# Combine stage of a decoder layer: the shift of the norms is made on VectorE instead of GpSimd

## The edit

GpSimd's two small operations in each of the 19 passes (the negation of the means, the product with the reciprocal root) go away. Right behind the reciprocal VectorE waits for its result and makes the shift in one operation, (mean times -1) times reciprocal root. The operation signals the semaphore on which ScalarE's norms waited before. Nothing else is moved.

```diff
             dve.reciprocal(mrs[p][:, lo:hi], mve[p][:, lo:hi]).then_inc(g_ve.of(q), 1)
-
-        def pool_negate_means(q):
-            lo, hi = halves(q)
-            pool.wait_ge(*g_mv(q))
-            pool.tensor_scalar(mmv[q % 2][:, lo:hi, 0], mmv[q % 2][:, lo:hi, 0], -1.0, None, ALU.mult).then_inc(g_nm.of(q), 1)
-
-        def pool_rescale_last(q):
-            lo, hi = halves(q)
-            p = q % 2
-            pool.wait_ge(*g_nm(q))
-            pool.wait_ge(*g_ve(q))
-            pool.tensor_tensor(nmr_m[p][:, lo:hi], mmv[p][:, lo:hi, 0], mrs[p][:, lo:hi], ALU.mult).then_inc(g_rs.of(q), 1)
+            dve.wait_ge(*g_ve(q))
+            dve.scalar_tensor_tensor(out=nmr_m[p][:, lo:hi], in0=mmv[p][:, lo:hi, 0], scalar=-1.0, in1=mrs[p][:, lo:hi],
+                                     op0=ALU.mult, op1=ALU.mult).then_inc(g_rs.of(q), 1)
...
                 dve_rescale_last(q - 1)
-            if q >= 1:
-                pool_rescale_last(q - 1)
...
                 pool_affine(q - 2)
-            if q < NS + 3:
-                pool_negate_means(q)
```

## What the kernel has to compute

```python
def layernorm(x, g, b, eps=1e-05):
    m = x.mean(-1, keepdims=True)
    v = ((x - m) ** 2).mean(-1, keepdims=True)
    return (x - m) * jax.lax.rsqrt(v + eps) * g + b
...
    moe = jnp.einsum('ebsd,bse->bsd', y, w)
    return layernorm(h + moe, g2, b2)
...
x = _layernorm(x + ffn(x), axis=-1)
```

## Baseline

| what | before |
|---|---|
| median of three runs | 1142.26 us |
| the profiled execution: its own time, its span | 1148.33 us, 1147.0 us |
| busy over the whole span: PE, DVE, ACT, POOL | 86%, 73%, 61%, 75% |
| end of the expert blocks, first combine work on GpSimd | 1055.35 us, 1064.08 us |
| starts of GpSimd's product in the middle of the stage | 1091.54, 1095.71, 1099.86, 1104.01, 1108.17 us |
| starts of VectorE's first mix operation, middle of the stage | 1091.17, 1095.32, 1099.48, 1103.64, 1107.79 us |
| last norm of the last step | 1142.99 us, 1.65 us long |

### Profiler output for the unedited kernel

The page is one execution under the profiler, slowest core; times in us unless marked ns, Lnnn a source line. Parts: engine busy times, 40 slices in busy tenths (PEclk is TensorE's granted clock), DMA queues, the critical chain, the costliest instruction groups (busy, mean ns, idle before and its releaser), DMA issues.

```text
span 1147.0 us, 49004 instructions
## 1 busy us (share of the span) xinstructions
PE 990.6 (86%) x19213; PEld 756.0 (66%) x19213; DVE 840.1 (73%) x2356; ACT 696.6 (61%) x1629; POOL 856.7 (75%) x830
## 2 busy tenths in 40 slices
PE   5888888878999999988989999869898999998552
PEld 2555555555666666665666666659898899998341
DVE  7667777687888888788787888746565677775685
ACT  2455555657666665655555655446766677776476
POOL 2677777776876766888887888876777777776696
PEclk8888888879999999999999999858999999999786
DMA  4566332323344333343343333222332355541562
GB/s 136 154 187 172 110 103 64 103 63 95 91 112 111 107 108 103 109 115 101 102 112 94 104 101 105 76 62 62 88 85 78 105 144 149 154 117 50 165 187 89
DMA packets 153184, 125.45 MB, mean 109 GB/s; under 512 B 22123, under 2 KB 141420, under 8 KB 152924
## 3 DMA queue, kind: packets, MB, share of 16 engines
q1 hardware_dynamic: 131996, 92.36, 29.3%
q0 software_dynamic: 8416, 17.38, 4.7%
q10 hardware_dynamic: 12544, 12.59, 3.7%
HBM read 45.64 MB, written 30.95 MB: 67 GB/s over the span
## 4 chain that ended last, share of the span: by engine, by line
PE 42%; POOL 21%; issue 14%; DVE 10%; ACT 9%; DMA 2%; ACTq 1%; POOLq 0%; DVEq 0%; SPq 0%
PE bank L1324 10%; PE bank L1333 9%; POOL Plo L870 8%; POOL block_rows L887 4%; PE bank L691 3%; POOL rstd L879 3%; DVE st L975 2%; PE bank L606 2%; PE bank L557 2%; PE bank L624 2%; ACT O L828 2%; PE bank L708 2%; POOL t L1554 1%; ACT O L966 1%; PE bank L585 1%
## 5 line engine op out<-in xcount | busy, mean ns | idle before, releaser
L870 POOL TENSOR_TENSOR Plo<-P 128x1024 f16<-128x1024 f32 x192 | 363.7, 1896 | 122.1 <-ACT P L822 73.3
L1377 POOL DMA_INDIRECT expert_rows<-yo,ix x135 | 166.6, 1234 | 57.2 <-issue 34.0
L1348 ACT ACTIVATE G<-bank,we 128x128 f32<-128x128 f32 x540 | 154.5, 369 | 67.4 <-PE bank L1324 67.3
L920 DVE TENSOR_REDUCE mx<-bank 128x16 f16<-128x1024 f32 x128 | 156.6, 1223 | 28.5 <-PE bank L533 27.5
L887 POOL DMA_INDIRECT block_rows<-xs,slots x128 | 132.5, 1035 | 39.9 <-issue 31.5
L578 PEld LDWEIGHTS bank<-Vh,P 64*128 64x128 bf16 x3072 | 122.1, 94 | 60.7 <-issue 35.5
L1324 PE MATMUL bank<-hTb,we 128*128 128x128 f32 x1080 | 147.2, 280 | 8.9 <-issue 6.0
L1359 DVE COPY we<-wx 128x1156 f32 x135 | 108.1, 801 | 55.5 <-issue 46.3
L578 PE MATMUL bank<-Vh,P 64*128 64x17 f16 (+1 forms) x3072 | 140.9, 170 | 8.9 <-ACT O L966 5.5
L1333 PE MATMUL bank<-we,G 128*128 128x128 f32 x1080 | 145.1, 278 | 0.4 <-ACT G L1348 0.4
L1324 PEld LDWEIGHTS bank<-hTb,we 128*128 128x128 f32 x1080 | 134.4, 196 | 12.7 <-issue 9.1
(11 more groups left out here) (201 smaller groups left out, 2062.4 us busy)
## 6 DMA issues: line engine op xcount, KB each, us to landing
Kst<-kh SPq DMA_DIRECT2D x192, 64.0 KB
Qz<-qh SPq DMA_DIRECT2D x192, 64.0 KB
xrow<-block_rows SPq DMA_DIRECT2D x135, 65.0 KB
y_t<-expert_rows SPq DMA_DIRECT2D x16, 512.0 KB, 4.1
Kst<-kl SPq DMA_DIRECT2D x96, 64.0 KB
Qz<-ql SPq DMA_DIRECT2D x96, 64.0 KB
xs<-x SPq DMA_DIRECT2D x16, 256.0 KB, 3.1
cT<-ctxt SPq DMA_DIRECT2D x16, 256.0 KB, 3.0
```

What stands on the lines that cost most here:

```text
L870: pool.tensor_tensor(Plo[n % 3][:, :], P32[n % 3][:, :], upper(n), ALU.subtract).then_inc(f_Pl.of(n), 1)
L920: dve.tensor_reduce(columns, bank[:, S_BANK:S_BANK + 2, :].rearrange("p r (j i k) -> p r j i k", i=2, k=S), AX_X, ALU.max, negate=True).th ...
L1348: i = act.activation(G[b][:, c, :], bank[:, 2 + p, c * P:(c + 1) * P], ACT.Gelu_apprx_tanh, bias=we[b][:, B1 + c:B1 + c + 1])
L1377: pool.indirect_dma_start(ydst[:, :], bass.IndirectOffsetOnAxis(ix2[s % DEEP][:, :], 0), yo[s % DEEP][:, :], None).then_inc(b_sc.of(s), 16)
```

## Forecast, written ahead of the run

The prediction took VectorE's loop with ScalarE's root as the limit, at about 4.32 us a pass. Some +1.9 us from first to last mix and about -1.2 us at the end gave +0.7 us: 1143.0 us, range 1140.6 to 1145.2.

## Timing with the edit

New time over old: 1.0044, so close to no change.

The changed kernel takes 1145.9 us (median of 38 runs), the kernel before 1141.7 us in the runs beside it; the ratio is 1.0044, 95% interval 1.0026 to 1.0063. It is slower by 5.0 us (3.0 to 7.2) by this ratio. The time lies above the forecast of 1143.0 us and above its range, which ended at 1145.2. The ratio leaves out the few runs in a slower state; the profiled execution of the kernel before was in that state too, but its operations in the combine stage are as long as those of the changed kernel (GpSimd's affine operations 1.26 to 1.27 us, the moments 0.64 us in both). Single runs of one kernel spread over 18 to 22 us. The profiled executions of the six kernels here, which are alike ahead of the combine stage, reach its first mix anywhere between 1051.6 and 1067.4 us, while within each of them the passes in its middle agree to 0.02 us, but for a single one here and there.

The account below looks back on a forecast made before the run.

Parts of the forecast that it names:

- The step that failed: New operation in VectorE's loop: estimated 0.2 us like the reciprocal, 0.13 to the mix, leaving 0.25 us added.
- The only rival that the forecast priced: New operation costs VectorE only 0.1 us a pass, overlapped with the reciprocal; pass stays 4.16, about 1140.5 us; faster 0.09.
- GpSimd's turn gets shorter by 0.5 us, and that is not the gain: Mid-stage, GpSimd's turn falls to about 3.65 us, but VectorE's loop is nearly as long as the pass, 4.16 us.
- VectorE's loop becomes the limit and grows: Reciprocal, mix, moments, ScalarE's root, next reciprocal: some 4.07 us alone, about 4.32 with the new operation, 0.17 longer pass.
- the slack at the root: In VectorE's loop, ScalarE's root starts 0.13 us after the moments, where an idle ScalarE took 0.04.
- The middle and the start of the stage cost 1.9 us: From first to last mix some +1.9 us, short first passes and slack lost near the start included.
- lost slack: Near the start of the combine stage, about 1.1 us of slack lost, counted within the +1.9 us.
- the three short passes: The first three passes of the stage, forecast at +0.25 us each.
- The tail gives 1.2 us back: At the end, a norm starts about 0.7 us sooner and three or four hand-overs save 0.15 each: about -1.2 us.
- The sum: Whole kernel: +0.7 us, nearly nothing; chance of within 0.2% 0.77, slower by over 0.2% 0.14.

## Review

### Why the forecast of no difference was wrong: a term was missing, the wait for the GpSimd operation under way

**The main cause.** The shift, minus the mean times the reciprocal root, is the operation that the change moved to VectorE. There it reads two tensors from SBUF, the means and the reciprocals. When it comes up GpSimd is in the middle of its affine part, and the shift does not end before GpSimd's operation has ended: it takes 0.42 to 0.43 us in the middle passes and 0.72, 0.88 and 0.97 us in others, always ending 0.01 to 0.03 us behind GpSimd, where it takes 0.16 to 0.17 us when nothing is in its way. With only the means and variances moved to PSUM it took 0.16 to 0.17 us in every pass, though GpSimd was at work at the same time. The pass, one round of the stage, then fell from 4.54 to 4.26 us, and the stretch from the first mix to the last norm from 80.64 to 75.23 us (75.64 before the change). The whole time came to 0.9977 of the kernel before (0.9948 to 1.0006), in place of 1.0044 (1.0026 to 1.0063). The collision is thus the whole loss. The Trainium skill, page "SBUF — State Buffer", section "Who interferes with whom", states it: "A DVE instruction with two SBUF inputs contends with a GpSimd instruction that reads SBUF", and one with at most one SBUF input outside the 2-port modes does not. The runs here agree on both halves (0.43 against 0.17 us). That a GpSimd operation which only writes SBUF would not block it, as the page adds, no run here shows.

**The step that failed.** The forecast added the shift to VectorE's loop with 0.13 us from its start to the mix behind it, from an estimate of 0.2 us for the operation, like the reciprocal beside it. No wait for another engine was in the sum. Measured, that time is 0.35 us in the middle passes of the changed kernel, and 0.08 to 0.09 us when GpSimd is out of the way or the means are in PSUM. The difference of 0.22 us is what lies between the forecast pass of 4.32 us and the measured one of 4.54. The reciprocal was a poor model for this: it has one input and takes 0.20 us also in the middle of a GpSimd operation. The only rival that the forecast priced was an operation cheaper than 0.2 us, none was dearer, and "slower by over 0.2%" got a chance of 0.14.

**GpSimd's turn gets shorter by 0.5 us, and that is not the gain.** Right as far as it goes, but the forecast treated the freed time as harmless. Before the change GpSimd's product, which needs the reciprocal of the pass, stood in its program ahead of the affine part, so that the affine part could not begin before that reciprocal:

```profile
1091.84 1.51 ACT L1559 ACTIVATE O<-bank,nmr_m,mrs 128x128 f32<-128x128 f32 x4 [0.93 <-POOL nmr_m L1546]
...
1095.71 0.20 POOL L1546 TENSOR_TENSOR nmr_m<-mmv,mrs 128x8 f32<-128x8 f32 x1
1095.87 1.04 POOL L1496 TENSOR_TENSOR y_wb<-y_t,wb 128x512 f32<-128x512 f32 x1
1096.87 1.27 POOL L1550 TENSOR_TENSOR O<-O,row 128x512 f32<-128x512 f32 x1
1098.31 1.27 POOL L1554 TENSOR_TENSOR t<-O,x2b 128x512 f32<-128x512 f32 x1 [0.17 <-POOL O L1550]
```

A step's affine part started 3.52 us after its first norm had ended (1093.35 to 1096.87). In the changed kernel it starts 0.09 us after it (1095.93 to 1096.02), ahead of the next shift. But then GpSimd's second affine operation has to wait for the last norm to give up a buffer, and this closed a ring: the shift ends, ScalarE's norms start 0.09 us later and end after 3.04 (1094.43 to 1097.47), GpSimd's operation starts 0.13 later and takes 1.26, the next shift ends 0.03 behind it. The sum is 4.55 us, the pass. The collision is therefore no accident that comes and goes, but falls in every pass of the middle. Two runs show it: with nothing but a wait added, which makes GpSimd stand where its product stood, the shift took 0.17 us and the pass 4.28 to 4.29; with a fourth buffer, so that the operation need not wait for that norm, the shift took 0.27 to 0.30 us and the pass 4.40.

**VectorE's loop becomes the limit and grows.** Right for the kernel without the collision; in the changed kernel itself the ring above, at 4.55 us, is longer than that loop and sets the pass. The root follows the moments by 0.04 us in the middle passes, so the slack at the root is gone as forecast. The pass without the collision was forecast at 4.32 us; it is 4.26 with the means in PSUM and 4.28 to 4.29 with GpSimd tied by a wait. The kernel before with a spare operation of the same form in VectorE's loop took 4.28 to 4.29 as well, so the operation without a collision costs 0.13 us a pass.

**The middle and the start of the stage cost 1.9 us.** They cost 4.96 us: 0.76 to the fourth mix and 4.20 over the 12 passes after it. The forecast's own terms (0.25 for each of three passes, 0.17 for each of twelve, less 1.1 of lost slack) add up to 1.7 rather than 1.9, a slip that changes nothing. Of them 0.75 were for the three short passes, and that this agrees with the 0.76 is partly luck: the first two cost 0.19 and 0.20, the third 0.37, because its shift had already waited for GpSimd (0.33 us). The 12 passes, forecast at about +0.9 by these terms, are where the missing wait shows. With GpSimd tied they cost 0.59 us and with the means in PSUM 0.44.

**The tail gives 1.2 us back.** Right as a mechanism, but eaten by the same collision. From the sixteenth mix to the last norm the changed kernel takes 14.41 us against 14.37, and two of the shifts there took 0.72 and 0.88 us. With the means in PSUM, where they took 0.17 and 0.16, it is 13.01: 1.36 us are given back.

**The sum.** Without the collision the stretch would have changed by -0.4 us (means in PSUM) or +0.9 us (GpSimd tied, with two shifts that still waited); the forecast was +0.7. The collision adds the 4.1 to 5.4 us that were measured on top.

### What to carry to other kernels

Before an operation with two SBUF operands is put on VectorE, look at what GpSimd does at that moment: in this kernel its price was then not its own duration but the rest of GpSimd's operation, up to 0.97 us in place of 0.17. Putting one operand in PSUM, or keeping GpSimd at rest at that point, took the wait away. And an operation taken off an engine also takes its waits away: ask where the engine will now run ahead to, which buffer stops it there, and on what its long operations then fall.

### What the runs showed of the hardware that was not expected

- Two VectorE operations of one form (SCALAR_TENSOR_TENSOR) behaved differently. The shift (two operands in SBUF, 128x8) waited for GpSimd; the mix (one in SBUF, one in PSUM, 128x128) ran beside GpSimd's operations in 1.12 to 1.13 us for four, against 1.11 to 1.13 before.
- The wait appears in the profile as a longer operation (0.43 us busy), not as idle time with a releaser. The view of waits for the middle of the changed kernel has no entry for it on VectorE. It is found by comparing one operation's durations over the passes (0.16, 0.42, 0.97 us) and its ends with those of GpSimd's operations.
- An added wait, with no other change, made the stage 4.1 us shorter (80.64 to 76.52 us).
